# Expert pairs done for two token tiles in turn, with gates fetched for 1024 tokens at once

**Profiler page.** The page is one execution under the profiler, slowest core; times in us unless marked ns, Lnnn a source line. Parts: engine busy times, 40 slices in busy tenths (PEclk is TensorE's granted clock), DMA queues, the critical chain, the costliest instruction groups (busy, mean ns, idle before and its releaser), DMA issues.

```text
span 1706.6 us, 34474 instructions
## 1 busy us (share of the span) xinstructions
PE 1562.1 (92%) x10042; PEld 956.4 (56%) x10042; DVE 1408.3 (83%) x2708; ACT 1116.0 (65%) x1458; POOL 301.8 (18%) x187
## 2 busy tenths in 40 slices
PE   3777669999999996699999999999999998999998
PEld 3555547877766765554444444444444336777776
DVE  5777779988888877689999999999999945666666
ACT  2222357877777774318888888888888885555565
POOL 0112300000000001140000000000000006777776
PEclk9787779999999997769999999999999999999999
DMA  9000037889998994731111111111111103233221
GB/s 297 10 9 3 9 96 158 170 165 167 167 164 171 168 162 147 269 107 40 40 39 39 39 38 38 39 44 38 38 38 38 40 15 95 77 87 86 80 85 51
DMA packets 98111, 152.02 MB, mean 89 GB/s; under 512 B 33856, under 2 KB 44424, under 8 KB 97160
## 3 DMA queue, kind: packets, MB, share of 16 engines
q1 hardware_dynamic: 88848, 134.67, 33.5%
q10 hardware_dynamic: 9216, 16.78, 3.3%
HBM read 134.22 MB, written 33.42 MB: 98 GB/s over the span
## 4 chain that ended last, share of the span: by engine, by line
PE 44%; DVE 13%; SPq 13%; issue 10%; ACT 2%; DMA 1%; DVEq 1%; POOL 0%; ACTq 0%; POOLq 0%
SPq L375 13%; DVE MX L862 10%; PE PD L1315 10%; PE PC L1330 7%; PE PD L1330 3%; PE PC L321 3%; PE PC L323 2%; PE PC L322 2%; PE PA L321 2%; PE PA L323 2%; PE PA L322 2%; PE PB L323 2%; PE PB L321 2%; PE PB L322 2%; PE PA L1299 2%
## 5 line engine op out<-in xcount | busy, mean ns | idle before, releaser
L862 DVE TENSOR_REDUCE MX<-PC 128x1 f32<-128x512 f32 x704 | 452.9, 683 | 10.7 <-PE PD L1330 5.7
L1048 ACT ACTIVATE EX<-PA 128x1024 f32<-128x1024 f32 x256 | 262.5, 1025 | 119.5 <-PE PA L1299 119.5
L1315 PE MATMUL PD<-EX,VA 128*32 128x256 f32 x4096 | 327.0, 391 | 2.5 <-ACT OSB L1053 0.7
L1330 PE MATMUL PC<-R,L 30*128 30x512 f32 x704 | 291.5, 508 | 6.2 <-ACT GTT L1040 2.0
L1048 ACT ACTIVATE EX<-PB 128x1024 f32<-128x1024 f32 x256 | 262.3, 1024 | 26.5 <-PE PB L1299 8.2
L560 POOL TENSOR_TENSOR HF<-AH,GB 128x512 f32<-128x512 f32 x128 | 209.6, 1640 | 147.8 <-DVE AH L905 147.6
L862 DVE TENSOR_REDUCE MX<-PD 128x1 f32<-128x512 f32 x320 | 219.0, 684 | 9.4 <-PE PD L1330 9.2
L768 DVE TENSOR_TENSOR HF<-SU,GB 128x512 f32<-128x512 f32 x256 | 176.9, 691 | 54.9 <-DMA GB<-gd 33.0
L1330 PEld LDWEIGHTS PC<-R,L 30*128 30x128 f32 x704 | 115.2, 186 | 152.7 <-DVE MX L862 123.2
L905 DVE SCALAR_TENSOR_TENSOR AH<-PB,COL,S 128x512 f32<-128x512 f32 x128 | 95.8, 749 | 121.0 <-ACT S L1092 113.1
L998 ACT ACTIVATE HH<-HF 128x512 fp32r<-128x512 f32 (+1 forms) x264 | 165.3, 626 | 38.2 <-DVE HF L768 35.5
(11 more groups left out here) (238 smaller groups left out, 2736.8 us busy)
## 6 DMA issues: line engine op xcount, KB each, us to landing
GB<-gd SPq DMA_DIRECT2D x512, 128.0 KB, 6.3
GB<-gd ACTq DMA_DIRECT2D x64, 256.0 KB, 3.2
L<-lsc SPq DMA_DIRECT2D x16, 512.0 KB, 4.0
R<-rsc SPq DMA_DIRECT2D x16, 512.0 KB, 4.8
od<-OSB SPq DMA_DIRECT2D x32, 256.0 KB, 2.0
lsc<-phd SPq DMA_DIRECT2D x8, 512.0 KB, 4.6
rsc<-phd SPq DMA_DIRECT2D x8, 512.0 KB, 7.9
WUL_RAW<-in_w_up SPq DMA_DIRECT2D x1, 2080.0 KB, 10.2
```

The costliest lines, as they stand in the source:

```text
L862: nc.vector.tensor_reduce(MX[gp][:, half, j, c4, h:h + 1], mb, AX.X, ALU.max).then_inc(sem["red"], 1)
L1048: fn(EX1[(2 * k + pair) % 4][:], (PA, PB)[pair][:], ACT.Exp, scale=SCALE).then_inc(sem["exq"], 1)
L1315: last = mm(bank(7)[32 * j:32 * j + 32, q:q + TB // 2], VA[par][:, kc, j, :], EX1[(2 * k + j // 2) % 4][:, x:x + TB // 2], start=(kc == 0 ...
L1330: mm(mb, L[gp][32 * j:32 * j + MR, P * c:P * c + P], R[gp][32 * j:32 * j + MR, TB * h:TB * h + TB], start=True, stop=True).then_inc(sem["m ...
```

**Old kernel.**

- time, median of 3 runs: 1704.59 us (1703.01 to 1722.48)
- the profiled execution: 1708.43 us, span 1706.6 us
- TensorE busy: 1562.1 us (92%)
- VectorE busy: 1408.3 us (83%)
- ScalarE busy: 1116.0 us (65%)
- SyncE's DMA queue (q1): 134.67 MB, 33.5% of the 16 engines' span
- granted TensorE clock, mean: 0.946

**Reference program.**

```python
    def _L0_ffn_ref(x, centroids, expert_biases, Ws_up, Ws_down, W_up, W_down):
        ...
        shared = jax.nn.silu(xf @ Ws_up) @ Ws_down
        aff = xf @ centroids.T
        ...
        w = jax.nn.sigmoid(sel)
        w = w / (jnp.sum(w, axis=-1, keepdims=True) + 1e-08)
        cw = jnp.zeros((T, E), dtype=x.dtype).at[jnp.arange(T)[:, None], idx].add(w)
        h = jax.nn.silu(jnp.einsum('td,edf->etf', xf, W_up))
        y = jnp.einsum('etf,efd->etd', h, W_down)
        routed = jnp.einsum('etd,te->td', y, cw)
        return (shared + routed).reshape(B, S, D)
```

**Patch.** The outer loop goes over four passes of two tiles. Within a pass, the counter q runs over 66 units: pair p = q // 2 for tile t = q % 2. A gate DMA brings 1024 tokens (256 KB instead of 128 KB), and there are 4 gate buffers of twice the size. The two tiles have an accumulator each, banks 5 and 4, and leave one after the other; YF holds two tiles.

```diff
-    TURN, TURN1 = LAG + 2, LAG1 + 2
+    TURNS, TURN1 = (LAG + 2, LAG + 5), LAG1 + 2
...
-    GBS = 8
+    GBS = 4
...
-        YF = sb("work", "YF", [P, TB])
-        GB = [sb("work", f"GB{i}", [P, TB]) for i in range(GBS)]
+        YF = sb("work", "YF", [P, 2, TB])
+        GB = [sb("work", f"GB{i}", [P, 2 * TB]) for i in range(GBS)]
...
-                        sp.wait_ge(sem["hf"], nth_free(n * UN0, p - GBS if p >= GBS else p - GBS - 1))
+                        sp.wait_ge(sem["hf"], nth_free(n * UQ, 2 * (p - GBS) + (1 if p >= GBS else -1)))
                     for i in range(2):
                         sp.dma_start(GB[p % GBS][64 * i:64 * i + 64, :],
-                                     gd[2 * p + i:2 * p + i + 1, bass.ds(n * TB, TB)].partition_broadcast(64)
+                                     gd[2 * p + i:2 * p + i + 1, bass.ds(n * (2 * TB), 2 * TB)].partition_broadcast(64)
                                      ).then_inc(sem[f"gb{p % GBS}"], 16)
...
+            def expert_pass(n, first):
+                for q in range(UQ):
+                    p, t = q // 2, q % 2
+                    soon = p + 3
+                    if first and t == 0 and soon % (PAIRS // WCH) == 0 and soon < PAIRS:
                         weights_low(soon // (PAIRS // WCH))
...
+                        tt(HF[q % 3][:], SU[q % 2][:], GB[p % GBS][:, TB * t:TB * t + TB], ALU.mult).then_inc(sem["hf"], 1)
...
+                    if not first and q in TURNS:
+                        add_experts(n - 1, TURNS.index(q))
...
+            def sums_out(n, t):
+                act.wait_ge(sem["down"], nth_free(n * UQ, UQ - 2 + t))
+                fn(YF[:, t, :], bank(5 - t), copy).then_inc(sem["yt"], 1)
...
-                    pe.wait_ge(sem["yt"], nth_free(n, -1))
-                mm3(bank(5), (WDH[0:M, u, :], WDL[0:M, u, :]), (HH[u % 3][0:M, :], HL[u % 3][0:M, :]),
+                    pe.wait_ge(sem["yt"], nth_free(n * 2, t - 2))
+                mm3(bank(5 - t), (WDH[0:M, u, :], WDL[0:M, u, :]), (HH[q % 3][0:M, :], HL[q % 3][0:M, :]),
                     u == 0, u == UN0 - 1).then_inc(sem["down"], 1)
...
+            def expert_pass(n, first):
+                for q in range(UQ):
+                    p, t = q // 2, q % 2
+                    tok = bass.ds(n * (2 * TB) + TB * t, TB)
...
+                    pe.wait_ge(sem["silu"], nth_free(n * UQ, q - 3))
...
+                    mm3(bank(q % 3)[0:M, :], (WUH[:, c], WUL[:, c]), (XTH[:, tok], XTL[:, tok]), True, True).then_inc(sem["up"], 1)
...
+                    if q >= LAG or not first:
+                        project_down(n, q - LAG)
+                    if not first and q in TURNS:
+                        turn_out(n - 1, TURNS.index(q))
```

More of the change, by code:

```diff
@@ L49, in build_program @@
     UN0 = PAIRS + 1
+    UQ = 2 * UN0
+    NP = NT // 2
     E1 = a["gate_w"].shape[1]
@@ L372, in load_gates @@
                     if p >= GBS or not first:
-                        sp.wait_ge(sem["hf"], nth_free(n * UN0, p - GBS if p >= GBS else p - GBS - 1))
+                        sp.wait_ge(sem["hf"], nth_free(n * UQ, 2 * (p - GBS) + (1 if p >= GBS else -1)))
                     for i in range(2):
                         sp.dma_start(GB[p % GBS][64 * i:64 * i + 64, :],
-                                     gd[2 * p + i:2 * p + i + 1, bass.ds(n * TB, TB)].partition_broadcast(64)
+                                     gd[2 * p + i:2 * p + i + 1, bass.ds(n * (2 * TB), 2 * TB)].partition_broadcast(64)
                                      ).then_inc(sem[f"gb{p % GBS}"], 16)
             load_gates(0, True)
-            with sp.Fori(0, NT - 1) as i:
+            with sp.Fori(0, NP - 1) as i:
                 load_gates(i + 1, False)
@@ L742, in low_half @@
             def low_half(n, q):
[L744 to L753, removed]
-                tt(xs, xs, bank(6), ALU.add).then_inc(sem["d_x"], 1)
@@ L756, in expert_tile, with add_experts @@
[L756 to L759, removed]
+                M = P if q % UQ // 2 < PAIRS else 64
+                dve.wait_ge(sem["hi"], nth_free(n * UQ, q))
+                dve.wait_ge(sem["down"], nth_free(n * UQ, q - 3))
+                tt(HL[q % 3][0:M, :], HF[q % 3][0:M, :], HH[q % 3][0:M, :], ALU.subtract).then_inc(sem["lo"], 1)
+            def add_experts(n, t):
+                dve.wait_ge(sem["ytp"], nth(n * 2, t))
+                xs = X[:, bass.ds(n * 8 + 4 * t, 4), :].rearrange("p s d -> p (s d)")
+                tt(xs, xs, bank(6), ALU.add).then_inc(sem["d_x"], 1)
@@ L760, in expert_tile @@
+            def expert_pass(n, first):
[3 more added lines that the diff above has]
+                    if first and t == 0 and soon % (PAIRS // WCH) == 0 and soon < PAIRS:
                         weights_low(soon // (PAIRS // WCH))
-                    if p >= 2 or not first:
-                        low_half(n, p - 2)
+                    if q >= 2 or not first:
+                        low_half(n, q - 2)
                     M = P if p < PAIRS else 64
-                    dve.wait_ge(sem["silu"], nth_free(n * UN0, p))
@@ L765, in expert_tile @@
-                    dve.wait_ge(sem["lo"], nth_free(n * UN0, p - 3))
+                    dve.wait_ge(sem["silu"], nth_free(n * UQ, q))
+                    dve.wait_ge(sem["lo"], nth_free(n * UQ, q - 3))
                     if p < PAIRS:
                         dve.wait_ge(sem[f"gb{p % GBS}"], (n * (PAIRS // GBS) + (p // GBS + 1)) * 32)
-                        tt(HF[p % 3][:], SU[p % 2][:], GB[p % GBS][:], ALU.mult).then_inc(sem["hf"], 1)
+                        tt(HF[q % 3][:], SU[q % 2][:], GB[p % GBS][:, TB * t:TB * t + TB], ALU.mult).then_inc(sem["hf"], 1)
@@ L769, in expert_tile @@
                     else:
[L770 to L779, removed]
+                        cp(HF[q % 3][0:M, :], SU[q % 2][0:M, :]).then_inc(sem["hf"], 1)
@@ L782, in _ @@
+                    if not first and q in TURNS:
+                        add_experts(n - 1, TURNS.index(q))
+            expert_pass(0, True)
+            with dve.Fori(0, NP - 1) as i:
+                expert_pass(i + 1, False)
+            low_half(NP, -2)
+            low_half(NP, -1)
+            for t in range(2):
+                add_experts(NP - 1, t)
             dve.wait_ge(sem["p_in"], 16 * 4)
@@ L993, in high_half @@
             def high_half(n, q):
[L994 to L1019, removed]
+                M = P if q % UQ // 2 < PAIRS else 64
+                act.wait_ge(sem["hf"], nth_free(n * UQ, q))
+                act.wait_ge(sem["down"], nth_free(n * UQ, q - 3))
+                fn(HH[q % 3][0:M, :], HF[q % 3][0:M, :], copy).then_inc(sem["hi"], 1)
+            def sums_out(n, t):
+                act.wait_ge(sem["down"], nth_free(n * UQ, UQ - 2 + t))
+                fn(YF[:, t, :], bank(5 - t), copy).then_inc(sem["yt"], 1)
@@ new lines, in expert_pass @@
+            def expert_pass(n, first):
+                for q in range(UQ):
+                    M = P if q // 2 < PAIRS else 64
+                    if not first and q in (LAG - 1, LAG):
+                        sums_out(n - 1, q - (LAG - 1))
+                    act.wait_ge(sem["up"], nth_free(n * UQ, q))
+                    act.wait_ge(sem["hf"], nth_free(n * UQ, q - 2))
+                    fn(SU[q % 2][0:M, :], bank(q % 3)[0:M, :], ACT.Silu).then_inc(sem["silu"], 1)
+                    if q >= 1 or not first:
+                        high_half(n, q - 1)
@@ L1021, in batch2 @@
+            expert_pass(0, True)
+            with act.Fori(0, NP - 1) as i:
+                expert_pass(i + 1, False)
+            high_half(NP, -1)
+            for t in range(2):
+                sums_out(NP - 1, t)
             def batch2(b, more):
@@ L1214, in project_down, with turn_out, expert_pass @@
             def project_down(n, q):
-                u = q % UN0
+                u, t = q % UQ // 2, q % 2
                 M = P if u < PAIRS else 64
-                pe.wait_ge(sem["lo"], nth_free(n * UN0, q))
+                pe.wait_ge(sem["lo"], nth_free(n * UQ, q))
                 if u == 0:
-                    pe.wait_ge(sem["yt"], nth_free(n, -1))
-                mm3(bank(5), (WDH[0:M, u, :], WDL[0:M, u, :]), (HH[u % 3][0:M, :], HL[u % 3][0:M, :]),
+                    pe.wait_ge(sem["yt"], nth_free(n * 2, t - 2))
+                mm3(bank(5 - t), (WDH[0:M, u, :], WDL[0:M, u, :]), (HH[q % 3][0:M, :], HL[q % 3][0:M, :]),
                     u == 0, u == UN0 - 1).then_inc(sem["down"], 1)
-            def turn_out(n):
-                pe.wait_ge(sem["yt"], nth_free(n))
-                pe.wait_ge(sem["d_x"], nth_free(n, -1))
+            def turn_out(n, t):
+                pe.wait_ge(sem["yt"], nth_free(n * 2, t))
+                pe.wait_ge(sem["d_x"], nth_free(n * 2, t - 1))
                 for s in range(4):
-                    last = tr(bank(6)[:, P * s:P * s + P], YF[:, P * s:P * s + P], IDN[:])
+                    last = tr(bank(6)[:, P * s:P * s + P], YF[:, t, P * s:P * s + P], IDN[:])
```

(25 more changed lines are left out.)

**Effect.** The changed kernel takes 1792.12 us (median of 4 runs, 1764.85 to 1888.0) against 1704.03 us before (4 runs). The runs scatter far more than those of before, and the granted clock with them, from 0.895 in the fastest to 0.811 in the slowest; the profiled execution took 1782.83 us, span 1781.0.

The account below looks back on a forecast made before the run. The first expert stage was taken as held below TensorE's matmul pace by gate waits on a nearly full DMA queue. Seven tiles' 26 us, plus one, less about one and 1 to 2, left 25: 1704.6 to 1680 us, range 1669 to 1696.

Parts of the forecast that it names:

- Nothing after the stage changes: Stages behind the first expert stage: claimed to stay as they were, so no time was added or taken there.
- The strongest rival of the prediction: First expert stage: longer broadcast rows no cheaper per byte, shallower four-buffer ring adds 0.3 us a unit, up to 1740 us; slower by over 2%: 0.06.
- The gain in the stage: First expert stage: gate waits go almost entirely, seven tiles give up 3.7 us each, 26 us; about 25 us net.
- the first tile: Start of the first expert stage: may gain a microsecond, as its weights are wanted half as fast.
- residual waits: First expert stage: some waits were expected to remain and keep 1 to 2 us of the gain.
- the tail: End of the first expert stage: two sums leaving one after the other were to cost about one us.
- The pace without waits: First expert stage: a unit every 1.36 us, 44.9 us per tile of 33 units, plus about 0.6 us for transposes.
- the cost of the waits: First expert stage: 49.4 us per tile before, 3.9 us of it above the unhindered pace, mostly VectorE waiting for gates.
- The reason for the gain: Gate transfers in the first expert stage: same bytes in half as many transfers, rows twice as long; about 306 GB/s against 180.

**Why the prediction was wrong.**

**The outcome, and its cause.** The time was forecast to fall by 25 us, from 1704.6 to 1680; it rose to 1792.12 us. The main cause is where the attention loop of the second block stands in TensorE's program. The change made the code ahead of it 851 instructions longer. The loop has 1759 instructions, 6.9 of the 256-instruction blocks in which they are fetched. It had started at the start of a block, and after its first round it ran without one fetch; 83 instructions further on in the block it no longer did. In each of six rounds the loop-back branch then took about 3.6 us instead of 0.2 and nine blocks were read again, and behind these gaps TensorE's clock was granted at half, for 7 to 140 us at a time. The shift alone shows it: 83 idle instructions in the kernel before, with nothing of the change, took it from 1706.1 to 1842.55 us, while 256 of them, a whole block, gave 1717.71 us. And it can be undone: with 173 idle instructions, which bring the loop back to its old place in the block, the changed kernel took 1684.69 us against 1703.94, 0.9897 times the time before, and its branch 0.2 us. That the loop no longer fits because a block too many pushes out its start is an inference from the counts of fetches; that its place in the block decides is what the runs show.

**The step that failed** is the sentence "Nothing after the stage changes". It was true of the source, of the data and of every instruction of the later stages, and false of their addresses. The loss behind the stage is 106.2 us in the profiled execution: 92.7 in the six rounds of the loop and 13.3 between the loop and the second expert loop. Of the 92.7 the gaps themselves are 20.0 us; the other 72.7 go with the slower clock, a mean of 0.82 over these rounds against 1.00 before, at which the same matmuls kept TensorE busy for 73.4 us more (560.98 against 487.56):

```profile
PE PA L1303 <- issue: 20.0, 6, 3.6
```

```profile
810.00:1393.00 583.00, 560.98 (x4634) 207.48 (x4632) 490.56 (x841) 405.38 (x409) 4.91 (x13) 0.82 0.10 35
```

The first line is the wait of TensorE for nothing that the profile shows (us, times, longest), in the six rounds; the second is the window over them (length, busy us of PE, PEld, DVE, ACT and POOL, then the clock, DMA share and GB/s); both are of the changed kernel. The window of before over the same rounds has the same matmuls in 490 us:

```profile
842.00:1332.00 490.00, 487.56 (x4632) 199.02 (x4632) 482.71 (x840) 404.73 (x408) 4.66 (x12) 1.00 0.12 40
```

The page "TensorE: Matmul & The Clock Gate" of the Trainium skill, section "HAM oscillation", describes loops in which a wait in each round lets the clock fall, so that the round starts slowly. The windows agree: around the first gap of the changed kernel the clock is 1.00 until the gap and 0.50 after it.

**The strongest rival of the prediction** was not this one. It was that longer gate rows would be no cheaper and a shallower ring would hold the stage back, up to 1740 us. The gates came in time: VectorE's wait for them, 26.2 us between 300 and 600 us before, is absent after. The time ended on that side for another reason.

**The gain in the stage** was right in kind and a little small. It was put at 3.7 us for each of seven tiles, 26 us, plus 1 for the first tile, less about 1 at the end and 1 to 2 of residual waits: 25 us. The stage ended 31.8 us earlier, about 7 more than forecast. The six tiles in the last three passes took 275.0 us instead of 302.6 (333.8 to 608.8 us against 338.7 to 641.3), 4.6 us less per tile; the first two ended 4.9 us earlier; the tail cost 0.7 (7.9 us instead of 7.2). The pace without waits was forecast well (45.5 us per tile, measured 45.8); the cost of the waits was put too low. The residual waits that were expected did not come, and the average of 49.4 us per tile before held most of an early tile that had hardly waited for gates (46.4 us, from 292.3 to 338.7, with 0.6 us of such waits), where the six behind it took 50.4 each. The old order varies, too: in two more profiles of it, those of the kernel before with 83 and with 256 idle instructions, these six tiles took 300.8 and 297.1 us.

**The reason for the gain** was half wrong. It was that the same bytes come in half as many transfers, with rows twice as long. With each transfer of 1024 tokens made as two of 512 again, the stage's three looped passes took 275.0 us against 274.9, with 0.4 us of waits for gates, and the queue was busy 59.1% of 250 us for 46.05 MB. So 128 KB transfers with rows of 2 KB are fast in the new order and were slow in the old one (93.1% of the same 250 us for 41.65 MB). What in the old order made them slow was not tested. What differs, among other things, is that the four reads of a pair now take neighbouring halves of each row, and that buffers are refilled for two tiles at a time.

**Left open.** How long the clock stays at half behind a gap: two runs of one program, the changed kernel with 16 idle instructions, took 1862.47 and 1744.88 us. Also open is why the clock falls once more after the loop, to 0.50 from 1445 to 1485 us in the changed kernel, where no branch was slow; this is most of the 13.3 us. The slow branch cannot be its whole cause: in the kernel before with 256 idle instructions, whose branch takes 0.2 us, the clock fell to 0.51 from 1399 to 1427 us, and the stretch behind the loop took 119.5 us against 114.0 before and 127.3 in the changed kernel. The 83 idle instructions that did harm stand together, and the 173 and 256 that did not are spread over three places; no run tried the latter together. How many instructions the loop may shift before it fails was not tried either: shifts of 83, 99 and 203 fail, 0 and 256 do not.

**What to carry to other kernels.**

When a change makes code longer or shorter ahead of a long loop, look at the loop-back branch and at the instruction queue of that loop before looking for a reason in the changed stage: here a branch of 3.6 us and 80 packets instead of 23 were the sign of 92.7 of the 106.2 us lost. This loop of 6.9 blocks was fast only at its place in the blocks. Check the place of such a loop after every edit ahead of it, and correct it with idle instructions where the engine has little to do (173 of them put the loop's entry off by 8.7 us). A shorter body may be safe at any place; no run here tried one. Before judging a change by its time, compare the later stages with those of before: an unchanged stage that takes longer is a finding of its own, and here it hid a gain of 32 us.

**What the runs showed of the hardware.**

- TensorE ran six rounds of a loop of 1759 instructions without a fetch, and the same loop, shifted by 83, 99 or 203 instructions, with nine block reads (16 KB each) per round and a branch of 3.3 to 3.9 us.
- Behind gaps of about 3.3 us (20.0 us in six) in a stream of matmuls the granted clock went from 1.00 to 0.50. It came back after some 12 us in one round and not within the 132 us of another, with TensorE busy for 128.36 of them.
- Six rounds of identical work took 490.3 us at full clock, and 583.0, 604.9, 615.7, 619.6 and 664.4 us in five profiles with the slow branch (the changed kernel; the kernel before with 83 idle instructions; the changed kernel with 120, with 120 and gates in transfers of 512 tokens, and with 16).
- Semaphore increments issued back to back on TensorE follow each other every 0.15 us (median): with 120 of them the time from the last branch of the expert loop to the entry of the next loop was 24.3 us instead of 7.9, 16.4 us more.
- Gate transfers of 128 KB landed after 6.8 us in one order of reads and after 3.0 us in another, with the same rows of 2 KB.
